# Causal attention with tiled TensorE products and normalisation after the values

## What was changed

Scores contract over the 64 rows of a head, two heads side by side in two row groups with a PSUM bank each. A pair works on two banks, so 12 units become 6 pairs. One mask product serves a bank. The exponentials are transposed unscaled; values write 32 output rows per head in four column groups, and a second set of products with a block of ones writes the row sums, already spread over 32 rows, to bank 7. At the end of each half of the heads, VectorE takes the reciprocal of the sums (128x512) and multiplies. The zeroed `qa` and `vz`, their memsets and the eight copies into `vz` go. The table for the exponential is loaded ahead by a tiny activation.

```diff
-        one_s = sb("one_s", [P, 1])
+        one_s = sb("one_s", [P, 32])
-        qa = sa("qa", [P, 16, T])
-        vz = sa("vz", [P, 2, 16, P])
+        qa = sa("qa", [P, 8, T])
+        v_s = sa("v_s", [P, 2, D])
+        rs = sa("rs", [P, D])
...
-        for r in range(2):
-            src = bank(6 + r).rearrange("p (t i d) -> p t i d", t=4, i=4)
-            for i in range(4):
-                VE = put("vector", lambda e, r=r, i=i, s=src: e.tensor_copy(
-                    vz[:, r, i::4, 32 * i:32 * i + 32], s[:, :, i, :]), [VT[r], VZ], "ve")
+        put("scalar", lambda e: e.activation(sq[0:1, 3:4], sq[0:1, 0:1], ACT.Exp), [SQ0], "exw")
+        for r in range(2):
+            VE = put("vector", lambda e, r=r: e.tensor_copy(v_s[:, r, :], bank(6 + r)), [VT[r]], "ve")
...
+        for g in range(2):
+            pairs += [(g, 1, [8 * g + k for k in range(4)]), (g, 1, [8 * g + 4 + k for k in range(4)]),
+                      (g, 0, [8 * g + k for k in range(8)])]
...
+        def a_scores(p):
+            g, qt, heads = pairs[p]
+            n = P * (qt + 1)
+            for i, h in enumerate(heads):
+                u, k = h % 2, i // 2
+                rows = slice(64 * u, 64 * u + 64)
+                put("tensor", lambda e, h=h, u=u, k=k, rows=rows, i=i: e.matmul(
+                    sbank(p, u)[:, n * k:n * k + n], qa[rows, h // 2, qt * P:qt * P + P], ka[rows, h // 2, 0:n],
+                    start=(i < 2), stop=False),
+                    [*QA[min(p, 1)], *KA[g], ROT] + ([EX[p - 2, u]] if p >= 2 else []))
+            c = 512 // n
+            for u in range(2):
+                o = sbank(p, u).rearrange("p (c n) -> p c n", c=c)[:, :, n - P:n]
+                SS[p, u] = put("tensor", lambda e, o=o: e.matmul(
+                    o, mk_s[:, 1, :], mk_s[:, 0:1, :].to_broadcast([P, c, P]), start=False, stop=True), [], "ss")
...
+        def a_pv(p):
+            g, qt, heads = pairs[p]
+            for bk in (6, 7):
+                for kt in range(qt + 1):
+                    for i, h in enumerate(heads):
+                        u, t, d = h % 2, h // 4, 32 * (h % 4)
+                        c = (i // 2) * (qt + 1) + kt
+                        o = bank(bk)[d:d + 32, T * (t % 2) + qt * P:T * (t % 2) + qt * P + P]
+                        lhs = v_s[:, kt, 32 * h:32 * h + 32] if bk == 6 else one_s[:]
...
+        def a_norm(g):
+            m = put("vector", lambda e: e.reciprocal(rs[:], bank(7)), [PV[3 * g + 2]], "rc")
+            AE[g] = put("vector", lambda e: e.tensor_tensor(
+                aT[:, 2 * g:2 * g + 2, :], bank(6).rearrange("p (t n) -> p t n", t=2),
+                rs[:].rearrange("p (t n) -> p t n", t=2), ALU.mult), [m], "ae")
+
+        for p in range(NU + 2):
+            if p < NU:
+                a_scores(p)
+                a_max(p, 0)
+                a_max(p, 1)
+            if 1 <= p <= NU:
+                a_trans(p - 1, 0)
+                a_trans(p - 1, 1)
+                a_evac(p - 1, 0)
+                a_evac(p - 1, 1)
+            if p < NU:
+                a_exp(p, 0)
+                a_exp(p, 1)
+            if p >= 2:
+                a_pv(p - 2)
+                if p % 3 == 1:
+                    a_norm((p - 2) // 3)
```

More of the change, by code:

```diff
@@ L136, in program @@
         wuh = sb("wuh", [P, 4, 8, P], F32R)
-        sm_s = sb("sm_s", [P, 12, 16])
+        sm_s = sb("sm_s", [P, 12, 8])
         aT = sb("aT", [P, 4, T])
@@ L155, in program @@
         rt = sa("rt", [32, 6, T])
-        w_s = [sa(f"w{i}", [P, 512]) for i in range(3)]
-        wT = [sa(f"wT{i}", [P, 512]) for i in range(3)]
+        w_s = [sa(f"w{i}", [P, 512]) for i in range(4)]
+        wT = [sa(f"wT{i}", [P, 512]) for i in range(4)]
         att.close()
@@ L458, in program @@
         for r in range(2):
-            m = put("tensor", lambda e, r=r: e.matmul(bank(0)[:, r:r + 1], zsum[:, r * P:r * P + P], one_s[:],
+            m = put("tensor", lambda e, r=r: e.matmul(bank(0)[:, r:r + 1], zsum[:, r * P:r * P + P], one_s[:, 0:1],
                                                       start=True, stop=True), [ZS, ONE, KPL[NB - 1]], "zs1" if r else None)
@@ L488, in program @@
             pass
-        QZ = put("gpsimd", lambda e: e.memset(qa[:], 0.0), [LAST, KPL[NB - 1], Nl[NB - 1], ZL[NB - 1]], "pz2")
-        OZ = put("gpsimd", lambda e: e.memset(ohT[:], 0.0), [ZA[NB - 1], QP], "pz2")
-        VZ = put("gpsimd", lambda e: e.memset(vz[:], 0.0), [], "pz2")
+        OZ = put("gpsimd", lambda e: e.memset(ohT[:], 0.0), [LAST, ZL[NB - 1], ZA[NB - 1]], "pz2")
         for r in range(2):
@@ L550, in rotate, with slots @@
             for d in dsts:
-                k = put("vector", lambda e, d=d: e.tensor_copy(d, src), [m, QZ], "ro")
+                k = put("vector", lambda e, d=d: e.tensor_copy(d, src), [m], "ro")
             return k
         QA, KA = [], []
-        rotate(1, QR, 0, [qa[64 * u + 32:64 * u + 64, u::2, :] for u in range(2)])
+        rotate(1, QR, 0, [qa[64 * u + 32:64 * u + 64, :, :] for u in range(2)])
         ROT = rotate(0, KR, 3, [ka[64 * u + 32:64 * u + 64, :, :] for u in range(2)])
+        def slots(w, n, i):
+            return w[64 * (i % 2):64 * (i % 2) + 32, 4 * n + i // 2:4 * n + 4:2, :]
@@ L557, in program @@
         for n in range(2):
-            KA.append(copies(n, ps[2], lambda i: ka[64 * (i % 2):64 * (i % 2) + 32, 4 * n + i // 2:4 * n + 4:2, :],
-                             [KT[n]], ["scalar"] * 4, "ka"))
+            KA.append(copies(n, ps[2], lambda i: slots(ka, n, i), [KT[n]], ["scalar"] * 4, "ka"))
         for n in range(2):
-            QA.append(copies(n, ps[1], lambda i: qa[64 * (i % 2):64 * (i % 2) + 32, 8 * n + i:8 * n + 8:4, :],
-                             [QT[n], QZ], ["scalar", "vector", "scalar", "vector"], "qa"))
+            QA.append(copies(n, ps[1], lambda i: slots(qa, n, i), [QT[n]], ["scalar", "vector", "scalar", "vector"], "qa"))
@@ L563, in program @@
+        put("scalar", lambda e: e.activation(sq[0:1, 3:4], sq[0:1, 0:1], ACT.Exp), [SQ0], "exw")
         for r in range(2):
-            src = bank(6 + r).rearrange("p (t i d) -> p t i d", t=4, i=4)
-            for i in range(4):
-                VE = put("vector", lambda e, r=r, i=i, s=src: e.tensor_copy(
-                    vz[:, r, i::4, 32 * i:32 * i + 32], s[:, :, i, :]), [VT[r], VZ], "ve")
-        units = []
-        for t in range(4):
-            units += [(1, [4 * t, 4 * t + 1]), (1, [4 * t + 2, 4 * t + 3]), (0, [4 * t + i for i in range(4)])]
@@ L572, in program @@
[L572 to L576, removed]
-            n = P * (qt + 1)
[L578 to L618, removed]
-            else:
[L620 to L649, removed]
+            VE = put("vector", lambda e, r=r: e.tensor_copy(v_s[:, r, :], bank(6 + r)), [VT[r]], "ve")
+        pairs = []
@@ new lines, in program, with sbank @@
+        for g in range(2):
+            pairs += [(g, 1, [8 * g + k for k in range(4)]), (g, 1, [8 * g + 4 + k for k in range(4)]),
+                      (g, 0, [8 * g + k for k in range(8)])]
+        NU = len(pairs)
+        SS, NM, EX, TR, WT, PV, AE = ({} for _ in range(7))
+        def sbank(p, u):
+            return bank(2 * (p % 2) + u)
+        def a_scores(p):
+            g, qt, heads = pairs[p]
+            n = P * (qt + 1)
+            for i, h in enumerate(heads):
[10 more added lines that the diff above has]
+                    o, mk_s[:, 1, :], mk_s[:, 0:1, :].to_broadcast([P, c, P]), start=False, stop=True), [], "ss")
@@ new lines, in a_max, with a_exp @@
+        def a_max(p, u):
+            g, qt, heads = pairs[p]
+            c = 4 // (qt + 1)
+            k = 2 * p + u
+            v = sbank(p, u).rearrange("p (c n) -> p c n", c=c)
+            m = put("vector", lambda e: e.tensor_reduce(sm_s[:, k, 0:c], v, AX_X, ALU.max), [SS[p, u]], "mx")
+            NM[p, u] = put("vector", lambda e: e.tensor_scalar(sm_s[:, k, 4:4 + c], sm_s[:, k, 0:c], -0.125, None,
+                                                               ALU.mult), [m], "mx")
+        def a_exp(p, u):
+            g, qt, heads = pairs[p]
+            n, k, w = P * (qt + 1), 2 * p + u, w_s[2 * (p % 2) + u]
+            for c in range(512 // n):
+                EX[p, u] = put("scalar", lambda e, c=c: e.activation(
+                    w[:, n * c:n * c + n], sbank(p, u)[:, n * c:n * c + n], ACT.Exp,
+                    bias=sm_s[:, k, 4 + c:5 + c], scale=0.125), [NM[p, u]] + ([TR[p - 2, u]] if p >= 2 else []), "ex")
@@ new lines, in a_trans, with a_evac @@
+        def a_trans(p, u):
+            for c in range(4):
+                TR[p, u] = put("tensor", lambda e, c=c: e.transpose(
+                    bank(4 + u)[:, c * P:c * P + P], w_s[2 * (p % 2) + u][:, c * P:c * P + P], id_s[:]),
+                    [EX[p, u], *KA[1]] + ([WT[p - 1, u]] if p else []), "tr" if c == 3 else None)
+        def a_evac(p, u):
+            wait = [TR[p, u]] + ([PV[p - 2]] if p >= 2 else [])
+            dst = wT[2 * (p % 2) + u]
+            if u == 0:
```

(18 more changed lines are left out.)

## The computation

```python
c_kv = x @ W_kv_down
k_rope = rotary(c_kv @ W_k_rope)
k = (c_kv @ W_k_up).reshape(B, T, 16, 32)
v = (c_kv @ W_v_up).reshape(B, T, 16, 32)
q = (x @ W_q).reshape(B, T, 16, 32)
q_rope = rotary(x @ W_q_rope)
scores = einsum('bqhd,bkhd->bhqk', q, k) + einsum('bqr,bkr->bqk', q_rope, k_rope)[:, None]
w = softmax(where(causal, -inf, scores / 8))          # T = 256
attn = einsum('bhqk,bkhd->bqhd', w, v).reshape(B, T, 512)
return attn @ W_o
```

## Baseline

| what | value |
|---|---|
| median of 3 runs | 609.11 us (608.99 to 610.55) |
| the profiled execution's own time | 609.51 us |
| its span | 607.6 us |
| mean granted TensorE clock | 0.991 of full |
| TensorE busy, 525 to 530 us | 5.00 of 5.00 us |
| TensorE busy, 545 to 550 us | 3.88 of 5.00 us |
| TensorE busy, 550 to 555 us (output projection) | 5.00 of 5.00 us |
| TensorE busy, 555 to 565 us (layer norm) | 5.25 of 10.00 us |
| granted clock, 515 to 560 us | 1.00 |
| granted clock, 565 to 570 us | 0.59 |

### Its profile

One profiled execution on the slowest core, in us unless ns is written; L12 is line 12 of the kernel. 1 busy time (PEld: TensorE's weight loads), 2 busy tenths in 40 slices (PEclk: granted clock), 3 DMA queues, 4 the chain that ended last, 5 costly groups with the idle time before them and its releaser, 6 DMA issues.

```text
span 607.6 us, 7578 instructions
## 1 busy us (share of the span) xinstructions
PE 586.2 (96%) x3010; PEld 491.1 (81%) x3010; DVE 457.8 (75%) x462; ACT 378.9 (62%) x436; POOL 8.9 (1%) x10
## 2 busy tenths in 40 slices
PE   7999999999999999999999999999999969997897
PEld 4788888888888888888888888888888838784896
DVE  5887877778787787877778787777878789876443
ACT  5776676767667676676767667676766555653221
POOL 1000000000000000000000000000000040000000
PEclk9999999999999999999999999999999999999799
DMA  8776775876757556564655647565462700000000
GB/s 337 264 302 262 265 279 208 324 287 272 259 191 281 194 224 227 190 264 180 246 205 210 246 174 271 178 239 218 197 246 100 277 1 2 0 1 2 0 1 36
DMA packets 17971, 116.36 MB, mean 192 GB/s; under 512 B 2256, under 2 KB 2704, under 8 KB 4624
## 3 DMA queue, kind: packets, MB, share of 16 engines
q1 hardware_dynamic: 17360, 115.29, 50.5%
q10 hardware_dynamic: 576, 0.59, 0.3%
HBM read 115.35 MB, written 0.52 MB: 191 GB/s over the span
## 4 chain that ended last, share of the span: by engine, by line
PE 90%; DVE 5%; ACT 2%; DMA 1%; issue 1%; SPq 0%; DVEq 0%
PE ps L379 44%; PE ps L331 22%; PE ps L348 12%; PE ps L678 4%; PE ps L703 2%; PE ps L630 2%; PE ps L581 1%; DMA rawt<-in_ctxt 1%; PE ps L494 1%; PE ps L511 1%; PE ps L611 1%; PE ps L655 1%; ACT w L595 1%; DVE qa L539 0%; DVE ka L551 0%
## 5 line engine op out<-in xcount | busy, mean ns | idle before, releaser
L379 PE MATMUL ps<-nl,zh 128*128 128x512 f32 x392 | 144.7, 389 | 0.2 <-DVE nl L403 0.2
L379 PE MATMUL ps<-nh,zh 128*128 128x512 f32 x392 | 144.7, 389 | 0.1
L379 PE MATMUL ps<-nh,zl 128*128 128x512 f32 x392 | 144.6, 389 | 0.0
L317 DVE TENSOR_TENSOR nl<-rawn,nh 128x2048 fp32r<-128x2048 f32 x48 | 110.0, 2292 | 27.3 <-issue 27.3
L358 ACT ACTIVATE zf<-ps 128x512 f32<-128x512 f32 x98 | 58.7, 599 | 94.7 <-PE ps L348 88.8
L363 DVE TENSOR_TENSOR zl<-zf,zh 128x1024 fp32r<-128x1024 f32 x49 | 60.1, 1226 | 73.0 <-ACT zh L362 73.0
L254 DVE TENSOR_TENSOR tl<-rawt,th 128x2048 fp32r<-128x2048 f32 x47 | 107.4, 2285 | 0.0
L315 ACT ACTIVATE nh<-rawn 128x2048 fp32r<-128x2048 f32 x48 | 91.6, 1909 | 0.0
L252 ACT ACTIVATE th<-rawt 128x2048 fp32r<-128x2048 f32 x47 | 89.6, 1907 | 0.0
L379 PEld LDWEIGHTS ps<-nl,zh 128*128 128x128 f32 x392 | 73.5, 188 | 15.8 <-DVE nl L403 0.6
L379 PEld LDWEIGHTS ps<-nh,zh 128*128 128x128 f32 x392 | 73.5, 188 | 15.6 <-issue 0.5
(11 more groups left out here) (165 smaller groups left out, 671.6 us busy)
## 6 DMA issues: line engine op xcount, KB each, us to landing
rawn<-in_ctxn SPq DMA_DIRECT2D x49, 1024.0 KB, 4.8
rawt<-in_ctxt SPq DMA_DIRECT2D x48, 1024.0 KB, 5.8
wd_s<-in_wd SPq DMA_DIRECT2D x2, 1024.0 KB, 7.8
wu_s<-in_wu SPq DMA_DIRECT2D x1, 2048.0 KB, 7.8
wg_s<-in_wg SPq DMA_DIRECT2D x1, 2048.0 KB, 7.7
rawt<-in_ctxt SPq DMA_DIRECT2D x2, 512.0 KB, 6.7
wv_s<-in_wvt SPq DMA_DIRECT2D x1, 1024.0 KB, 7.1
wq_s<-in_wq SPq DMA_DIRECT2D x1, 1024.0 KB, 7.9
```

The costliest lines, as they stand in the source:

```text
L317: Nl[b] = put("vector", lambda e: e.tensor_tensor(nl[b % 2][:], rawn[b % 2][:], nh[b % 2][:], ALU.subtract), [n_ld[b], Nh[b]] + [AV[k] for ...
L379: AV[b] = put("tensor", lambda e, z=z, n=n, i=i, j=j, r=r: e.matmul(bank(4 + r), z[:, j * T + r * P:j * T + r * P + P], n[:, j * D:(j + 1) ...
```

## Measured

The edit hardly moved the run time (-0.33%).

| kernel | median us | lowest to highest | ratio to before, 95% interval |
|---|---|---|---|
| before, 11 runs beside it | 609.20 | 608.97 to 610.55 | 1 |
| after, 11 runs | 607.41 | 606.86 to 608.87 | 0.9967 (0.9958 to 0.9977) |

The change gives 1.8 us, where 4.1 us was forecast. The profiled execution of after took 608.87 us, the longest of its 11, with a span of 607.1 us against 607.6 us before. So the two traces are 0.5 us apart, the medians 1.8 us.

The account below looks back on a forecast made before the run. TensorE was taken to set most of the pace. 17.5 + 10 + 1 = 28.5 us against 31.7 us gains 3.2 us; with maxima 0.5 us earlier and a possibly cheaper reciprocal, 605.0 us, range 599.5 to 611.0.

Parts of the forecast that it names:

- The tiles overlap: Attention products on TensorE: two row groups about halve the scores; values and row sums 6.5 us at best, 10 us allowed.
- The strongest way to a slower kernel: Tiles do not overlap: values and sums twice 12.9 us, stretch near 43 us, time near 619 us; any slowdown 0.20.
- Five pairs at 3.5 us each: First five of six attention pairs: about 3.5 us each, above ScalarE's 2.6 us, 17.5 us in all.
- The reciprocal's price: VectorE's normalising of the row sums: 6.5 ns a column, 3.4 us for 512, estimated from two measured rows.
- The hope held beside it: Reciprocal on VectorE at one column a cycle, which would save up to 3 us more.
- The drain of the last pair: Exposed end of the attention, from the last pair's maxima through values to reciprocal and multiply: 10 us.
- The first normalising exposes 1 us: Normalising of the first half of the heads, mid-attention: perhaps 1 us exposed.
- Nothing is lost behind the stretch: From the end of normalising on, output projection included: the sum had no term for any loss.
- a mild form of the other side: Idle at the attention's end lowers TensorE's clock under the output projection: near 609 us; any slowdown 0.20.
- The maxima start 0.5 us earlier: Start of the attention's softmax: maxima no longer follow eight small copies, so they begin 0.5 us sooner.

Follow-up runs that it names:

- the variant with 5.38 us: Against the changed kernel, a plain copy replaced the reciprocal in the second half only; 601.94 us, ratio 0.9876 to before.

## Afterwards

### Why the gain came out at less than half of the forecast

**The cause.** Forecast were 605.0 us in a range of 599.5 to 611.0 us; it became 607.41 us, inside the range but with less than half of the gain: 1.8 us instead of 4.1 us. What was missing lies mostly behind the attention's stretch (first maximum to end of normalising, for which 28.5 us were forecast and 27.5 us measured, against 31.7 us before): there the prediction added nothing. TensorE idles for 4.2 us during the last normalising, and its granted clock falls from 1.00 to 0.50 (2.4 to 1.2 GHz) as the output projection starts, which then takes 5.41 us instead of 3.71 us. With 18 products of zeros put into that gap the clock stayed at 1.00, the projection took 3.72 us and the kernel 604.55 us. With a plain copy in place of the last reciprocal the idle shrank to 1.5 us, the projection took 3.72 us too, and the kernel 601.94 us.

The tiles and what goes with them are worth far more than 1.8 us. The reciprocal of the row sums, spread over 128x512 elements, takes VectorE 3.35 us each time and stands in the chain both times. With a plain copy (0.70 us) in its place in both halves the kernel takes 599.98 us. The last reciprocal was in the forecast with its full price, the first one with 1 us of the 2.6 us that it cost.

**The tiles overlap: right, and better than forecast.** The prediction allowed 10 us for values and row sums together; they took 7.6 us (3.9 and 3.7), against 12.9 us for the values alone before. In steady state 32 records take 1.01 us where eight took 0.89 us, 3.5 times as fast a record. The wide scores, forecast at half, went from 9.1 to 4.5 us. The Trainium skill, TensorE: Matmul & The Clock Gate, "Part 3: Packing small matmuls", tells of products in different groups of the array running concurrently, with a measured speedup of 2.38 for three column tiles; the trace agrees on the effect, with 3.5 for four. The strongest way to a slower kernel, tiles that do not overlap, did not come about. It is a real danger, though: with the same products queued group by group, a pair's values and sums took 2.39 us and the kernel 613.55 us, slower than before the change, and that with part of the overlap left. (The prediction's stretch near 43 us for no overlap is not worked out there; 31.7 us plus another 12.9 us would be 44.6 us.)

**Five pairs at 3.5 us each: too long, and the sum does not hold together.** Half of the scores' 14.7 us (9.1 for the wide, 5.6 for the narrow), the 10 us allowed for values and sums and the transposes' 7.4 us make 24.8 us, or 4.1 us a pair. A wide pair took 3.3 us (from the values at 525.74 us to the next pair's at 529.01 us). The five pairs took 17.7 us where 17.5 us and 1 us of normalising were forecast, but 2.6 us of them are normalising, so the pairs alone took 15.1 us.

**The reciprocal's price: right.** From two rows, 159 ns for two columns and 172 ns for four, the prediction worked out 6.5 ns a column and 3.4 us for 512. It measured 3.35 us, 4.8 times the multiply of the same shape (0.69 us). The hope held beside it, one column a cycle and up to 3 us saved, was wrong; 0.4 us of the forecast gain hung on it. The Trainium skill, VectorE: DVE Perf Modes, "First, the fixed hardware budget", calls Reciprocal an iterative divide with a repeat count of 8. The 4.8 times measured here fit an operation that repeats, but not a price of eight times.

**The drain of the last pair: right.** Forecast as 10 us, it took 9.8 us (537.62 to 547.45).

**The first normalising exposes 1 us: wrong.** It exposed 2.6 us in the trace and 2.0 us in the medians (601.94 us with only the last reciprocal replaced, 599.98 us with both). The sixth pair's maxima stand behind it on VectorE, so ScalarE waited 2.5 us for them, and TensorE then had nothing to do. That the stretch came to 27.5 us, near the 28.5 us forecast, is partly luck: this error of 1.6 us stood against 2.4 us that the pairs were quicker. Moving that normalising behind the maxima was no cure: the fourth pair's values then waited longer for it, the last transposes queued behind them, TensorE idled for 5.3 us, and the kernel took 611.11 us.

**Nothing is lost behind the stretch: wrong, and this is the step that sank the number.** The prediction named a fall of the clock under the output projection, but only as a mild form of the other side, near 609 us, outside the sum. It happened. From the end of normalising to the end of the span after needs 59.7 us where before needed 57.7 us: 1.7 us in the projection, 0.3 us later. Only the 1.7 us is sure: it came back in every kernel with a last reciprocal and nothing in the gap, while the rest, from there to the end of the span, took from 52.8 to 54.2 us over the seven traces. The trace of before held the warning: between 558 and 563 us TensorE was busy for 0.7 us of 5 us, and its clock stood at 0.50 from 563 to 569 us.

**The maxima start 0.5 us earlier: not borne out.** In the profiled execution the first maximum came at 519.96 us instead of 518.19 us. In the five variants, which are the same up to there but for the order of the first scores in one, it came at 517.58 to 518.80 us, 518.35 us on average. The eight small copies did go from VectorE's chain, but TensorE's own queue now sets the start: the value projection and the first scores stand right ahead of the maximum in the chain. Most of the 1.8 us is a matter of the execution. Some 0.8 us of it was there before the attention began (488.34 us in before, 489.10 us in after, at the last products of the cross-attention); only in this trace was the clock at 0.50 from 9 to 11 us, which may be the reason. The rest came after the first layer norm, where TensorE runs at 0.50 for a while: the first projections took from 5.38 to 6.55 us in the six traces with the change, 6.11 us in that of after and 5.39 us in that of before. In the variant with 5.38 us the first maximum came at 517.58 us, 0.6 us earlier than before. Whether the change makes the fall worse stays open.

Together: 4.2 us won in the stretch, 2.0 us lost behind it, some 0.2 us ahead of it, makes 2.0 us; the medians say 1.8 us. The forecast had 3.2 us in the stretch, nothing behind it, 0.5 us ahead of it and 0.4 us for a cheaper reciprocal.

### What to carry to other kernels

Before a chain of products is made shorter, ask which engine must finish before the next stage and what it does there at full width: here one 128x512 reciprocal took 3.35 us, more than the values and sums of three pairs (1.01 us each). The Trainium skill, TensorEngine Tiling (Array Packing), "PSUM Bottleneck", warns that tiling speeds up TensorE but not the evacuation of PSUM; the trace agrees: VectorE's normalising, which reads PSUM, stands in the chain twice, with 4.0 and 4.1 us. And count an idle TensorE twice, once for the wait and once for the stage behind it, if the windows show its clock falling after such a gap elsewhere in the same trace.

### What the runs showed of the hardware that was not expected

- Extra products of zeros made the kernel 3.0 us faster. 1.7 us of it is the output projection, over which the clock stayed at 1.00 where it had fallen to 0.50 after 4.2 us of idle.
- A move that took a 2.5 us wait from ScalarE made an idle of 1.9 us on TensorE into one of 5.3 us, with the clock at 0.50 behind it.
- The order of products decides the overlap of column groups (1.01 against 2.39 us for 32 records). Four wide score records of one row group followed by four of the other lost nothing, while eight narrow ones followed by eight did (1.64 against 1.09 us).
- A column group's weight load of 32 columns took 110 ns on average, and the records still followed one another every 32 ns (1.01 us for 32).
